# Two expert steps placed inside the last cross attention, and block order changed, in a decoder layer on one core

## The diff under test

The first two gate/up steps are issued inside the last cross attention, one before turn(3), one after context(3). All four turns of that block's second norm into x2T, and its norms 2 and 3, move into the expert stage (turns after steps 2 and 4, norms in steps 1 and 2). Logits, routing and the turn of the combine weights move to steps 5, 7 to 9 and 10. Low parts on GpSimd are cut into slices, and the low part of the second group goes from VectorE to GpSimd in the first pass. In the first pass the block order puts (w=1, block 0) ahead of (w=0, block 3). On ScalarE the copies y_hi and f_hi of the first group come earlier; the load of the second group waits for the second tile's softmax shift.

```diff
-
-        return k // (BLOCKS * ROWS) % 2, k // ROWS % BLOCKS, k % ROWS
+    FIRST_ORDER = ((0, 0), (0, 1), (0, 2), (1, 0), (0, 3), (1, 1), (1, 2), (1, 3))
+
+    def turn_of(nb, first):
+
+        return FIRST_ORDER[nb] if first else (nb // BLOCKS % 2, nb % BLOCKS)
...
-        pool.tensor_tensor(y_lo[:, :, cols(n)], src, y_hi[:, :, cols(n)].bitcast(F32), ALU.subtract).then_inc(s_ylo, 1)
+        for m in range(KC):
+            ins = pool.tensor_tensor(y_lo[:, m, cols(n)], src[:, m], y_hi[:, m, cols(n)].bitcast(F32), ALU.subtract)
+        ins.then_inc(s_ylo, 1)
     def f_hi_out(act, w, part):
         s = slice(part * 768, (part + 1) * 768)
         act.activation(f_hi[:, w, s], f_raw[:, w, s], ACT.Copy).then_inc(s_fhi, 1)
...
-    F_LO_STEPS = (5, 15)
-
-    def f_lo_part(dve, w, g, part):
-
-        dve.wait_ge(s_fhi, g * 3 + part // 2 + 1)
+    f_hi_step = lambda w, first: (17 if first else 14) if w == 0 else 4
+    f_lo_step = lambda w, first: (18 if first else 15) if w == 0 else 5
+
+    def f_lo_part(eng, w, g, part):
+
+        eng.wait_ge(s_fhi, g * 3 + part // 2 + 1)
         s = slice(part * 384, (part + 1) * 384)
-        ins = dve.tensor_tensor(f_lo[:, w, s], f_raw[:, w, s], f_hi[:, w, s].bitcast(F32), ALU.subtract)
+        ins = eng.tensor_tensor(f_lo[:, w, s], f_raw[:, w, s], f_hi[:, w, s].bitcast(F32), ALU.subtract)
         if part == F_PARTS - 1:
...
-    TURN_C = 7
-
-
-    X2_STEP, LOGITS_STEP, ROUTE_STEPS = 0, 1, (1, 2, 3, 4, 5, 6)
+    X2_STEPS, LOGITS_STEP, ROUTE_STEPS, TURN_C = (2, 4), 5, (7, 7, 8, 8, 9, 9), 10
...
                     hi(k - 1)
-                if first and k == X2_STEP:
-                    x2T_out(LAST, 2, 7)
-                    x2T_out(LAST, 3, 5)
-                if first and k == LOGITS_STEP:
+                if first and k in X2_STEPS:
+                    for i in range(2):
+                        x2T_out(LAST, 2 * X2_STEPS.index(k) + i, 4 + i)
+                if first and k == LOGITS_STEP + 1:
                     act.wait_ge(s_lsub, BLOCKS)
                     act.activation(rt[:, 1], rt[:, 0], ACT.Exp).then_inc(s_lexp, 1)
-                if first and k == 3:
+                if first and k == LOGITS_STEP:
                     y_hi_out(act, LAST)
...
                     if k == 4:
                         act.wait_ge(s_fload[1], it * 32 + 32)
                     f_hi_out(act, 1, k - 4)
-                if 14 <= k < 17 and not last:
-                    if k == 14:
+                part = k - f_hi_step(0, first)
+                if 0 <= part < 3 and not last:
+                    if part == 0:
                         act.wait_ge(s_fload[0], it * 32 + 64)
-                        act.wait_ge(s_d, base + STEPS // 2)
-                    f_hi_out(act, 0, k - 14)
+                        act.wait_ge(s_d, base + (5 if first else 4) * ROWS)
+                    f_hi_out(act, 0, part)
                 if last and k == FINAL_STEP + 3:
...
     def ffn_pool(pool):
+        for part in range(F_PARTS):
+            f_lo_part(pool, 1, 1, part)
...
         load(0, 0)
-        load(1, 1)
         for n in range(LAST):
             store_c(n)
+        sp.wait_ge(s_sub, 8 * LAST + 4)
+        load(1, 1)
         keep_x2(LAST)
         store_c(LAST)
...
                     load_c(w, 2 * it + w + 2, n)
...
-                if first and nb == LAST:
+                w, n = turn_of(nb, first)
+                if first and w == 0 and n == LAST:
...
-                if 0 <= k - F_LO_STEPS[0] < F_PARTS:
-                    f_lo_part(dve, 1, 2 * it + 1, k - F_LO_STEPS[0])
-                if 0 <= k - F_LO_STEPS[1] < F_PARTS and not last:
-                    f_lo_part(dve, 0, 2 * it + 2, k - F_LO_STEPS[1])
-                if first and k == LOGITS_STEP:
+                for w, g in ((1, 2 * it + 1), (0, 2 * it + 2)):
+                    part = k - f_lo_step(w, first)
+                    if 0 <= part < F_PARTS and not (first and w == 1) and not (last and w == 0):
+                        f_lo_part(dve, w, g, part)
+                if first and k == 0:
+                    residual2(LAST, 3, 6)
+                if first and k in (NORM2_STEP, NORM2_STEP + 1):
+                    norm2(LAST, 2 + k - NORM2_STEP)
+                if first and k == LOGITS_STEP + 1:
                     shift_logits(LAST, LAST_LOGITS)
-                if first and k in ROUTE_STEPS:
-                    route(LAST, ROUTE_STEPS.index(k))
+                for part in range(6):
+                    if first and k == ROUTE_STEPS[part]:
+                        route(LAST, part)
                 if last and k in (FINAL_STEP + 1, FINAL_STEP + 2):
...
+    def ffn_up(pe, it, k, first):
+        base = it * STEPS
+        w, n, j = place(k, first)
+        f = 2 * (k % 2)
+        if j == 0 and n == 0:
+            pe.wait_ge(s_fhi, 3 * (2 * it + w) + 3)
+            pe.wait_ge(s_flo, 2 * it + w + 1)
+        if first and j == 0 and w == 0:
+            pe.wait_ge(s_ylo, n + 1)
+        if first and k == 0:
+            pe.wait_ge(s_sub, 8 * BLOCKS)
+        if first and k == 1:
+            pe.wait_ge(s_at, 4 * BLOCKS)
+        if not first or k >= 2:
+            pe.wait_ge(s_su, base + k - 1)
+        for gu, s in ((0, s_g), (1, s_up)):
+            for kc in range(KC):
+                mm = split_matmuls(pe, bank(f + gu), gate_up(f_hi[:, w], kc, gu, j), gate_up(f_lo[:, w], kc, gu, j),
+                                   y_hi[:, kc, cols(n)], y_lo[:, kc, cols(n)], kc == 0, kc == KC - 1)
+            mm.then_inc(s, 1)
...
                 if first and k == 0:
                     pe.wait_ge(s_r2, 4 * BLOCKS)
-                    pe.wait_ge(s_x2T, 4 * BLOCKS)
                 if j == 0:
                     pe.wait_ge(s_acc, it * NB + k // ROWS + 1)
...
             for k in range(STEPS):
-                up(k)
                 if not first or k >= 2:
+                    ffn_up(pe, it, k, first)
                     dn(k - 2)
-                if first and k == X2_STEP:
-                    pe.wait_ge(s_x2T, 4 * BLOCKS - 2)
-                    turn_x2(LAST, 2, 7)
+                if first and k in X2_STEPS:
                     pe.wait_ge(s_ct, 8 * BLOCKS)
-                    turn_x2(LAST, 3, 5)
+                    pe.wait_ge(s_x2T, 4 * LAST + 2 * X2_STEPS.index(k))
+                    for i in range(2):
+                        turn_x2(LAST, 2 * X2_STEPS.index(k) + i, 4 + i)
                 if first and k == LOGITS_STEP:
...
                     y_lo_out(pool, n)
-                    if n == 0:
-                        f_lo_out(pool, 0, 0)
+                    for part in range(F_PARTS if n == 0 else 0):
+                        f_lo_part(pool, 0, 0, part)
...
                     cT_out(act, m)
+                y_hi_out(act, 0)
                 expo(0)
                 turned(0)
+                act.wait_ge(s_fload[0], 32)
+                f_hi_out(act, 0, 0)
                 expo(1)
+                f_hi_out(act, 0, 1)
                 context(0)
-                y_hi_out(act, 0)
+                f_hi_out(act, 0, 2)
                 expo(2)
                 turned(1)
+                y_hi_out(act, 1)
                 context(1)
-                act.wait_ge(s_fload[0], 32)
-                f_hi_out(act, 0, 0)
                 turned(2)
                 expo(3)
                 context(2)
-                f_hi_out(act, 0, 1)
+                y_hi_out(act, 2)
                 turned(3)
-                f_hi_out(act, 0, 2)
-                xout(0)
                 context(3)
-                xout(1)
-                y_hi_out(act, 1)
-                y_hi_out(act, 2)
...
                 norm2(b, 0)
+                residual2(b, 2, 6)
                 norm2(b, 1)
-                residual2(b, 2, 6)
-                norm2(b, 2)
-                residual2(b, 3, 6)
-                norm2(b, 3)
         over_blocks(dve, linear, pairs, cross)
-        ffn_vector(dve, own, shift_logits, route)
+        ffn_vector(dve, own, residual2, norm2, shift_logits, route)
...
             def xout(t):
-                if following:
-                    pe.wait_ge(s_ct, 8 * b + 6)
+                pe.wait_ge(s_ct, 8 * b + 6)
                 if t >= 1:
                     pe.wait_ge(s_x2T, 4 * b + t)
-                turn_x2(b, t, 5 if following else 7)
...
                 context(2)
+                ffn_up(pe, 0, 0, True)
                 turn(3)
                 project(2)
-                xout(0)
                 context(3)
-                xout(1)
+                ffn_up(pe, 0, 1, True)
                 project(3)
```

More of the change, by code:

```diff
@@ L264, in build, with place @@
     NB = 2 * BLOCKS
-    def place(k):
-        return k // (BLOCKS * ROWS) % 2, k // ROWS % BLOCKS, k % ROWS
+    FIRST_ORDER = ((0, 0), (0, 1), (0, 2), (1, 0), (0, 3), (1, 1), (1, 2), (1, 3))
+    def turn_of(nb, first):
+        return FIRST_ORDER[nb] if first else (nb // BLOCKS % 2, nb % BLOCKS)
+    def place(k, first):
+        return (*turn_of(k // ROWS, first), k % ROWS)
```

(33 more changed lines are left out.)

## What the kernel has to compute

```python
def reference(x, ctx, ...):                 # x (32, 64, 256), ctx (32, 64, 64): 2048 tokens
    x = layernorm(x + linear_attention(x))
    # cross attention, 16 heads, rotary embedding on queries and context:
    scores = einsum("bhsr,bhlr->bhsl", q_r, k_r)
    attn = softmax(scores)
    ctx_c = einsum("bhsl,bld->bhsd", attn, kv_r)
    x = layernorm(x + project(ctx_c))
    # experts: 32, inner size 96, top 8 by softmax of x @ gate_weight.T, then weights under TAU dropped
    combine = routing(x)                    # (tokens, 32), zero where an expert is not chosen
    for e in range(32):
        g, u = split(x @ gate_up[e].T)
        out += (silu(g) * u) @ down[e].T * combine[:, e]
    return layernorm(x + out)
```

## Where the time went without the edit

| quantity | value |
|---|---|
| median of 3 runs | 906.95 us (905.99 to 907.01) |
| profiled execution: time, span | 906.57 us, 904.8 us |
| TensorE matmuls busy | 849.5 us, 94% of the span |
| VectorE busy | 636.6 us, 70% |
| chain that ended last | PE 81%, DVE 12%, issue 3% |
| three VectorE operations of a step (su, hc, h_lo) | 688, 721 and 684 ns |
| one norm of one tile on VectorE, undisturbed (470.47 to 473.34) | 2.9 us |
| one step on TensorE, undisturbed (501.06 to 505.14) | 4.1 us |
| last cross attention and start of the expert stage | about 440 to 515 us of the span |

### One profiled run, no edit

How to read it: one execution, slowest core, us unless ns; L and a number is a source line. 1 busy time by engine, 2 the same in 40 slices (tenths; PEclk the granted TensorE clock), 3 DMA queues, 4 the chain that set the end, 5 groups by cost and what they waited for, 6 DMA issues and landing times.

```text
span 904.8 us, 15074 instructions
## 1 busy us (share of the span) xinstructions
PE 849.5 (94%) x5696; PEld 669.2 (74%) x5696; DVE 636.6 (70%) x1390; ACT 280.6 (31%) x502; POOL 126.5 (14%) x101
## 2 busy tenths in 40 slices
PE   5989999998999989999797999999999999999994
PEld 4967678675786767777565788888888888888873
DVE  3565787876878788779677876656666666656557
ACT  5521143211431124220353423223332323232232
POOL 2023401333013330133113100000000000000021
PEclk9999999999999999999898999999999999999997
DMA  9210000100001000000310041010302021000001
GB/s 353 97 36 1 1 3 1 47 2 17 3 1 47 1 17 1 1 25 4 125 61 23 1 130 61 23 65 1 111 18 70 0 81 40 23 1 1 1 24 70
DMA packets 12692, 35.90 MB, mean 40 GB/s; under 512 B 1488, under 2 KB 2384, under 8 KB 12112
## 3 DMA queue, kind: packets, MB, share of 16 engines
q1 hardware_dynamic: 12624, 34.98, 11.0%
HBM read 30.33 MB, written 2.36 MB: 36 GB/s over the span
## 4 chain that ended last, share of the span: by engine, by line
PE 81%; DVE 12%; issue 3%; ACT 1%; POOL 1%; DMA 0%; ACTq 0%; DVEq 0%; POOLq 0%; another core or an unknown queue 0%
PE ps L243 20%; PE ps L244 19%; PE ps L245 19%; PE ps L1404 6%; PE ps L1486 4%; PE ps L1477 2%; PE ps L1284 2%; PE ps L1462 1%; PE ps L1453 1%; PE ps L1320 1%; PE ps L1238 1%; POOL roped L727 1%; DVE prod L1028 1%; DVE small L255 1%; DVE stats L927 1%
## 5 line engine op out<-in xcount | busy, mean ns | idle before, releaser
L500 DVE TENSOR_TENSOR su<-sg,ps 128x512 f32<-128x512 f32 x96 | 66.0, 688 | 133.3 <-PE ps L245 132.1
L243 PE MATMUL ps<-y_hi,f_hi 128*128 128x512 f32 x384 | 150.9, 393 | 0.0
L244 PE MATMUL ps<-y_lo,f_hi 128*128 128x512 f32 x384 | 150.0, 391 | 0.0
L245 PE MATMUL ps<-y_hi,f_lo 128*128 128x512 f32 x384 | 150.0, 391 | 0.0
L370 ACT ACTIVATE sg<-ps 128x512 f32<-128x512 f32 x96 | 57.4, 598 | 264.6 <-PE ps L245 264.6
L727 POOL TENSOR_TENSOR roped<-prod 128x512 f32<-128x512 f32 x64 | 80.8, 1285 | 175.8 <-DVE prod L1028 175.8
L1028 DVE TENSOR_TENSOR prod<-ps,ropeq 128x512 f32<-128x512 f32 x128 | 79.4, 683 | 26.8 <-PE ps L245 26.3
L245 PEld LDWEIGHTS ps<-y_hi,f_lo 128*128 128x128 f32 x384 | 72.5, 189 | 15.3
L244 PEld LDWEIGHTS ps<-y_lo,f_hi 128*128 128x128 f32 x384 | 72.5, 189 | 15.0
L243 PEld LDWEIGHTS ps<-y_hi,f_hi 128*128 128x128 f32 x384 | 72.5, 189 | 15.0
L243 PE MATMUL ps<-xT_hi,a_hi 128*128 128x512 f32 x192 | 78.4, 408 | 2.8 <-DVE xT_lo L953 2.8
(11 more groups left out here) (157 smaller groups left out, 1372.2 us busy)
## 6 DMA issues: line engine op xcount, KB each, us to landing
cb<-routing SPq DMA_DIRECT2D x32, 256.0 KB
f_raw<-in_L_ffn_gate_up_proj SPq DMA_DIRECT2D x8, 768.0 KB, 5.3
f_raw<-in_L_ffn_down_proj SPq DMA_DIRECT2D x8, 384.0 KB, 5.9
xb<-in_x SPq DMA_DIRECT2D x4, 512.0 KB, 3.8
lq<-in_L_xattn_Wq SPq DMA_DIRECT2D x1, 2048.0 KB, 13.9
x2T_all<-in_L_xattn_Wo SPq DMA_DIRECT2D x1, 2048.0 KB, 8.0
x2T_all<-x2T SPq DMA_DIRECT2D x4, 512.0 KB, 3.3
out<-res SPq DMA_DIRECT2D x4, 512.0 KB, 2.6
```

Source lines behind the costliest of these rows:

```text
L243: pe.matmul(dst, l_hi, r_hi, start=first, stop=False, skip_group_check=check)
L244: pe.matmul(dst, l_hi, r_lo, start=False, stop=False, skip_group_check=check)
L245: return pe.matmul(dst, l_lo, r_hi, start=False, stop=last, skip_group_check=check)
L500: dve.tensor_tensor(su[:, k % 2], sg[:, k % 2], bank(2 * (k % 2) + 1), ALU.mult).then_inc(s_su, 1)
```

## A guess before measuring

TensorE was taken to bound the kernel except where it waits for VectorE. 9.5 us gone less 3.5 us of new costs (2, 1 and 0.5) gave 6 us net, for 901.0 us, range 896.0 to 906.5.

## On the chip

Run time stayed within half a per cent, down by 0.22%.

| | before | changed |
|---|---|---|
| median of 9 runs | 906.95 us (905.38 to 907.44) | 904.01 us (903.55 to 906.14) |
| profiled execution: time, span | 906.57 us, 904.8 us | 903.55 us, 901.8 us |

The ratio is 0.9978 with a 95% interval of 0.9969 to 0.9988. So the kernel is faster, by 2.9 us in the medians, about half of the 6 us that were forecast, and by 2.0 us by the ratio, with an interval of 1.1 to 2.8 us. The changed kernel's nine times fall into two clusters, six of 903.55 to 904.15 us and three of 905.12 to 906.14 us, and the median lies in the lower one.

What follows compares the result with a forecast made beforehand.

Steps and rivals of the forecast that it cites:

- The gaps and their clock: End of the last cross attention: TensorE waits of 0.90, 3.31 and 1.90 us and 3.4 us of low clock go, 9.5 us.
- The packed routing: Expert steps 7 to 9, routing two parts to a step, norms in steps 1 and 2: 1.52 us wait grows, 2 us more.
- The low part that ends in step 23: Expert stage: the next group's low part ends only in step 23, just before its first use, costing about 1 us.
- Copies and subtractions among the softmax: Last cross attention: earlier copies and sliced subtractions among the softmax cost about 0.5 us.
- The sum: Whole kernel: 9.5 us of waits and low clock gone, less 3.5 us of new costs, net 6 us faster.
- The way to a slower kernel: Four softmax turns delayed 1 us each, four steps stalled 2 us each: 12 us against 9.5, 909.5 us; slower 0.11.
- Collisions: VectorE beside GpSimd's 5.13 us subtraction: cutting it into six bounds one collision near 0.9 us; one operation took 3.91 us before.

## Afterwards

### Why the prediction was half right

**The main cause.** The change made the kernel faster by 2.9 us in the medians (906.95 to 904.01) because it filled three gaps of TensorE in the last cross attention, as the traces show, and by no more because it opened a new one in the expert stage: the down product of step 6 waited 4.80 us for an accumulation that VectorE ran behind step 7's routing. With the routing's exponential moved one step earlier and that accumulation moved ahead of the routing, and all else of the change left as it was, the wait was 0.50 us and the kernel took 900.62 us.

**The gaps and their clock: right.** It was said that waits of 0.90, 3.31 and 1.90 us and 3.4 us of low clock go, 9.5 us in all. In the trace after, the three waits are gone, and the granted clock of 480 to 500 us rose from 0.83, a mean over stretches at 1.2 and at 2.4 GHz, to the full 2.4 GHz. Before the first fall TensorE had stood idle for 3.31 us and before the second for 1.90; in the changed kernel expert steps stand there.

**The packed routing: this step failed.** It was said that with two routing parts to a step the wait of 1.52 us grows by 2 us. It grew by 3.28 us, to 4.80, and a low clock came behind it: seven matmuls at about 0.43 us instead of 0.23, 1.4 us. So the term was 4.7 us and not 2. The growth was put down to VectorE's packed work alone. What was left out is the order in which the engines take their work and what they meet, in three places, each taken away in a run of its own:

- The exponential needs another table on ScalarE. The wait for its input, the exponential, a copy and the load back stood ahead of step 7's SiLU, which started at 512.71 us; the load for the exponential itself was hidden, as it had ended 1.6 us before that input came. With logit shift and exponential one step earlier the SiLU started at 510.44, the wait fell to 2.84 us, and the kernel took 902.27 us.
- The accumulation stood behind the two routing parts, 2.33 us. Moved ahead of them, the wait fell to 2.46 us, and the kernel took 902.68 us.
- GpSimd's subtractions stretched two VectorE operations of step 7 from 0.69 us to 1.20 and 1.76. With the high copies that feed the subtractions one step earlier the two were back at 0.69 and 0.68, a copy of 0.83 us was gone from ahead of the SiLU as well, and the wait fell to 2.48 us; the two effects were not measured apart. But two operations of a norm now met the subtractions, the down product of step 2 waited 1.84 us instead of 0.42, and the kernel took 903.37 us, which the spread of the runs does not tell from 904.01.

With all three the wait was gone and the clock stayed full, for 900.79 us. With the first two alone 0.50 us of it was left, for 900.62 us, so the order on ScalarE and VectorE is the main part of the missed term.

**The low part that ends in step 23: right.** It was said that the next group's low part is ready only just before its first use, for about 1 us; 1.30 us was measured at the start of the second pass, and 1.31 to 1.33 in all five edited kernels.

**Copies and subtractions among the softmax: right in kind.** About 0.5 us was said for earlier copies and sliced subtractions there; the turn of tile 2 waits 0.85 us that it did not wait before. Two multiplications of SBUF tiles on VectorE, on the way to that wait's end, took 1.26 and 0.81 us instead of 0.69 each while a GpSimd subtraction ran; no run took this collision away, so the cause is read from the trace alone.

**The sum.** Gone: 9.5 us. Come: 4.7 + 1.30 + 0.85 = 6.85 us where 3.5 were forecast. That leaves 2.65 us, against 2.9 measured in the medians and 2.0 by the ratio. That it comes so near is partly luck. Waits of 0.36 and 0.34 us that went, and one of 0.42 that came behind a norm, are not in it. Of the 3.0 us between the two profiled executions, 0.8 had already arisen at 440 us (matmuls of one kind start there at 440.82 before and at 440.00 after), ahead of everything that the change moved; from there to the start of the second pass the changed kernel gained 2.3 us. The way to a slower kernel that was named, all four softmax turns delayed by 1 us each and four stalls of 2 us, did not come: one turn waits 0.85 us, and there is one stall of 4.80.

**What was not the cause.** The trace after shows a lower clock from 440 to 460 us (0.76 and 0.73, before 0.82 and 0.84). Kernels with the same instructions in that stretch gave 0.81 and 0.84, and 1.00 in its first half, so it changes from one execution to the next and is not put down to the change.

**Collisions.** It was said that cutting GpSimd's subtraction into six bounds one collision near 0.9 us. Beside the sixths the longest stretch in the changed kernel is 0.81 us (1.50 for 0.69, in the softmax), as was said; 1.07 us (1.76 for 0.69, in step 7) came beside a subtraction cut in two. Before the change one VectorE operation took 3.91 us for 0.22. Of VectorE's operations in step 7, those with both inputs in SBUF were stretched while GpSimd ran (1.20 and 1.76 us for 0.69), and the product that reads one input from PSUM took 0.69 us although GpSimd was at work. The Trainium skill says the same on its page "SBUF — State Buffer", section "Who interferes with whom": a tensor_tensor with both inputs in SBUF contends with GpSimd's reads. The trace agrees.

**Table loads.** In the trace after each table load takes 1.28 us, and the SiLU starts 1.30 us after its load (511.41 to 512.71). The Trainium skill's page "ScalarE: Activation LUTs", section "What ACT_TABLE_LOAD costs", has about 1.28 us for the load, which agrees, and a drain of about 1.38 us with it for each switch, which no gap of this trace shows; the measurement decides, and a switch costs 1.3 us here.

### What to carry to other kernels

When work is moved out of a gap into a busy stage, price the stage it lands in by the order of each engine's queue and not by its busy share: look for the one operation that frees a buffer for the bottleneck engine, and keep everything that can wait behind it. An activation of another table puts two table loads, 1.28 us each here, ahead of whatever ScalarE does next for the bottleneck, so place it where its consumer has slack. Moving a GpSimd operation that collides only helps if the place where it lands has slack.

### What the runs showed of the hardware

The clock's answer to a gap of TensorE is not a function of its length alone. In the 10 us from the end of the wait on, the granted clock was 0.84 after 4.80 us, 0.69 after 2.84 us, 0.83 after 2.46 us, and 1.00 after 2.48 us. In two kernels the same down product waited 1.84 and 1.83 us, and the clock of the next 10 us was 0.83 in one and 1.00 in the other. Each figure is from one profiled execution.
